# Subtracting the row maxima of attention scores on TensorE: small matmuls with a zero-stride stationary operand in place of GpSimd diagonals

### What does this kernel compute?

```python
# x: 64 images of 3x96x96; 36 patches of 16x16 each; D=256, 16 heads of 16
h = patches(x) @ tok_W.T + tok_b                      # (64, 36, 256)
h = h + attention(layernorm(h), w_qkv, w_out, b_out)  # with rope on q and k
...
gates = top2_of_softmax(router(layernorm(h)))         # 8 experts, two kept per token
for q_w, q_b, k_w, k_b, v_w, v_b, o_w, o_b, g in experts:   # 8 of them
    q, k, v = ...
    scores = einsum('bhqd,bhkd->bhqk', q, k) * scale
    p = jax.nn.softmax(scores, axis=-1)               # the row maximum is subtracted here
    o = einsum('bhqk,bhkd->bhqd', p, v)
    acc = acc + (o @ o_w.T + o_b) * g[..., None]
return h + acc
```

### What does the change do?

The subtraction becomes 32 matmuls for a pair instead of two. For each half c, each of eight head positions n and each image j of the pair, the stationary operand is one column of row maxima, 64 partitions of it, repeated 36 times by a stride of zero; the moving operand is the negative diagonal of 36 columns in bf16 (`own_row`). The row maxima are written in bf16. GpSimd's `spread_max` is gone, `subtract_maxima` waits for VectorE itself, and `reduce_max` waits for the scores of two pairs earlier before it writes its buffer again. Two matmuls with a zero operand (`clear_scores`) run once before the first stage, so that the PSUM rows that the small tiles don't write hold numbers; a memset on GpSimd makes their operand.

```diff
-        same_slot = sb("same_slot", [P, P], BF16)
+        own_row = sb("own_row", [P, T], BF16)
+        cleared = sb("cleared", [P, NH * T], BF16)
...
-        rowmax = sb("rowmax", [P, 2, 2, NH])
-        maxdiag = sb("maxdiag", [P, 2, 2, NH, T], BF16)
+        rowmax = sb("rowmax", [P, 2, 2, NH], BF16)
...
                 for c in range(2):
-                    wait(("maxdiag_ready", 2 * k + c + 1))
-                    mm(scb[:, c, 0:NH * T], same_slot[:], maxdiag[:, k % 2, c].rearrange("p h t -> p (h t)"), start=True, stop=False)
+                    wait(("max_ready", 2 * k + c + 1))
+                    for n in range(NH):
+                        for j in range(2):
+                            mm(scb[positions(j), c, n * T:(n + 1) * T], rowmax[slot(j), k % 2, c, n:n + 1].to_broadcast([SLOT, T]),
+                               own_row[slot(j)], start=(n == 0), stop=False)
+
+            def clear_scores():
+
+                for c in range(2):
+                    mm(scb[:, c, 0:NH * T], cleared[:, 0:P], cleared[:], start=True, stop=True)
...
             maxima(0, 0)
+            clear_scores()
             project_v(0, 1)
...
-            v.tensor_copy(same_slot[:], const("same_slot")).then_inc(S["tiles_ready"], 1)
+            v.tensor_copy(own_row[:], const("negdiag")).then_inc(S["tiles_ready"], 1)
...
                 if k >= 2:
-                    dve.wait_ge(S["maxdiag_ready"], 2 * (k - 1))
+                    dve.wait_ge(S["score_done"], k - 1)
...
+            g_.memset(cleared[:], 0.0).then_inc(S["tiles_ready"], 1)
...
-            def spread_max(s, p):
-
-                k = s * PAIRS + p
-                if k >= 2:
-                    pool.wait_ge(S["score_done"], k - 1)
-                for c in range(2):
-                    pool.wait_ge(S["max_ready"], 2 * k + c + 1)
-                    g_.tensor_tensor(maxdiag[:, k % 2, c], rowmax[:, k % 2, c].unsqueeze(2).to_broadcast([P, NH, T]),
-                                     const("negdiag").unsqueeze(1).to_broadcast([P, NH, T]), ALU.mult).then_inc(S["maxdiag_ready"], 1)
-
```

More of the change, by code:

```diff
@@ L56 @@
 _at = 0
-for _n, _w in (("ident", P), ("negdiag", T), ("xmask", 2), ("ones_slot", 32), ("same_slot", P), ("cos", T), ("sin", T),
+for _n, _w in (("ident", P), ("negdiag", T), ("xmask", 2), ("ones_slot", 32), ("cos", T), ("sin", T),
                ("iota", NE), ("eps", 1),
@@ L80, in constants @@
     put("ones_slot", valid[:, None] & (row[:, None] // SLOT == np.arange(32)[None] % 2))
-    put("same_slot", valid[:, None] & valid[None] & (row[:, None] // SLOT == row[None] // SLOT))
     theta = (1.0 / np.float32(10000.0) ** (np.arange(0, HD, 2, dtype=np.float32) / np.float32(HD))).astype(np.float32)
@@ L184, in build @@
             "bias_masked q_done q_cast q_prep k_done k_kept k_prep vt_done vt_ready v_done v_free_0 v_free_1 "
-            "max_mm max_ready maxdiag_ready score_done exp_done pv_done rsum_ready o_ready "
+            "max_mm max_ready score_done exp_done pv_done rsum_ready o_ready "
             "out_done out_read out_added "
@@ L195, in build @@
         block = ctx.enter_context(nc.Block())
-        NTILES = 4
+        NTILES = 5
         LAST = STEPS - 1
@@ L1261, in _ @@
             add_rope(1, 0)
-            spread_max(0, 0)
             add_rope(1, 1)
-            for p in range(1, PAIRS):
-                spread_max(0, p)
             for t in range(3):
                 split_w(2, t)
-            spread_max(1, 0)
             for s in range(1, STEPS):
                 for p in range(PAIRS):
[L1271 to L1274, removed]
                     if s == 3 and p == 0:
```

### Where does the old version spend its time?

One profiled execution on the slowest core, in us unless ns is written; L12 is line 12 of the kernel. 1 busy time (PEld: TensorE's weight loads), 2 busy tenths in 40 slices (PEclk: granted clock), 3 DMA queues, 4 the chain that ended last, 5 costly groups with the idle time before them and its releaser, 6 DMA issues.

```text
span 195.0 us, 8989 instructions; the slowest of 8 cores (190.1 to 195.0 us)
## 1 busy us (share of the span) xinstructions
PE 170.6 (87%) x3952; PEld 138.1 (71%) x3952; DVE 137.4 (70%) x306; ACT 114.5 (59%) x245; POOL 112.8 (58%) x137
## 2 busy tenths in 40 slices
PE   7879996888789788899898879989998999998980
PEld 6779874667668666678676658867877878885670
DVE  0003777558346679688999869996997896999782
ACT  3012754745596678896676466846956966662120
POOL 8200355730222127685585758999987985963921
PEclk9979999999999999999999999999999999999997
DMA  7859930000000160121200182314341003010002
GB/s 154 238 164 277 314 138 3 5 5 0 3 0 3 40 125 7 54 67 49 57 3 7 32 246 63 87 34 129 78 151 35 3 7 87 5 32 5 3 3 61
DMA packets 7061, 13.54 MB, mean 69 GB/s; under 512 B 1256, under 2 KB 2800, under 8 KB 7024
## 3 DMA queue, kind: packets, MB, share of 16 engines
q1 hardware_dynamic: 6592, 12.09, 22.1%
q10 hardware_dynamic: 432, 0.88, 1.8%
HBM read 12.67 MB, written 0.30 MB: 67 GB/s over the span
## 4 chain that ended last, share of the span: by engine, by line
PE 55%; DVE 13%; POOL 9%; DMA 8%; issue 7%; ACT 4%; ACTq 1%; DVEq 0%; POOLq 0%
PE proj L324 23%; PE scb L468 6%; POOL maxdiag L1256 5%; DMA xpix<-in_pixels 5%; PE valb L500 4%; PE scb L456 4%; PE mxb L445 3%; DVE rowmax L963 3%; PE valb L488 3%; PE proj L396 3%; DMA gate_all<-gate_dram 3%; DVE rsum L976 2%; PE valb L324 2%; POOL h L1233 2%; ACT VP L765 2%
## 5 line engine op out<-in xcount | busy, mean ns | idle before, releaser
L1256 POOL TENSOR_TENSOR maxdiag<-rowmax,ct 128x288 bf16<-128x288 f32 x72 | 47.7, 683 | 53.3 <-DVE rowmax L963 52.9
L963 DVE TENSOR_REDUCE rowmax<-mxb 128x8 f32<-128x288 f32 x72 | 29.5, 452 | 14.4 <-PE mxb L445 14.0
L976 DVE RECIPROCAL rsum<-valb 128x144 f32<-128x144 f32 x35 | 36.7, 1050 | 3.4 <-PE valb L488 3.1
L774 ACT ACTIVATE probs<-scb 128x576 f32<-128x576 f32 x36 | 23.5, 652 | 26.2 <-PE scb L468 26.1
L324 PE MATMUL proj<-x_hi,w_hi 128*128 128x288 f32 x84 | 27.5, 328 | 3.0 <-DVE gated L1012 0.9
L1247 POOL TENSOR_TENSOR w_lo<-wx,w_hi 128x512 fp32r<-128x512 f32 x21 | 26.5, 1278 | 0.0
L954 DVE TENSOR_SCALAR KM<-kf,ct 128x288 bf16<-128x288 f32 x36 | 23.6, 695 | 4.1 <-ACT kf L712 3.2
L324 PE MATMUL proj<-x_lo,w_hi 128*128 128x288 f32 x84 | 24.8, 295 | 0.0
L468 PE MATMUL scb<-QM,kf 32*36 32x72 f32 x1152 | 24.6, 222 | 0.1
L324 PE MATMUL proj<-x_hi,w_lo 128*128 128x288 f32 x84 | 24.6, 293 | 0.0
L324 PEld LDWEIGHTS proj<-x_hi,w_hi 128*128 128x128 f32 x84 | 15.7, 187 | 9.1 <-issue 4.0
(11 more groups left out here) (164 smaller groups left out, 315.1 us busy)
## 6 DMA issues: line engine op xcount, KB each, us to landing
wx<-in_wqkv SPq DMA_DIRECT2D x15, 256.0 KB, 3.1
wx<-in_wqkv SPq DMA_DIRECT2D x3, 768.0 KB, 10.7
wo<-in_wout SPq DMA_DIRECT2D x8, 256.0 KB, 4.3
gate_all<-gate_dram SPq DMA_DIRECT2D x8, 144.0 KB, 3.5
w<-in_w_attn SPq DMA_DIRECT2D x2, 512.0 KB, 5.5
xpix<-in_pixels ACTq DMA_DIRECT2D x1, 432.0 KB, 9.5
tokw<-in_tok_W SPq DMA_DIRECT2D x1, 384.0 KB, 7.5
ct<-in_table SPq DMA_DIRECT2D x1, 375.0 KB, 9.4
```

Of the source, the lines that this page charges most:

```text
L774: act_f(probs[:, k % 2].rearrange("p c h t -> p c (h t)"), scb[:, :, 0:NH * T], ACT.Exp, scale=HD ** -0.5)\
L963: v.tensor_reduce(rowmax[:, k % 2, c], mxb[:, c, 0:NH * T].rearrange("p (h t) -> p h t", t=T), AX, ALU.max)\
L976: v.reciprocal(rsum[:, k % 2], (bank[2] if at_end else valb[k % 2])[:, HT:2 * HT]).then_inc(S["rsum_ready"], 1)
L1256: g_.tensor_tensor(maxdiag[:, k % 2, c], rowmax[:, k % 2, c].unsqueeze(2).to_broadcast([P, NH, T]), const("negdiag").unsqueeze(1).to_broad ...
```

### How fast was the old version?

| | before |
|---|---|
| median of three runs | 196.13 us (196.08 to 196.53) |
| the profiled execution's own time | 197.1 us |
| its span on the slowest core | 195.0 us (190.1 to 195.0 over the cores) |
| busy: TensorE, VectorE, ScalarE, GpSimd | 170.6, 137.4, 114.5, 112.8 us |
| TensorE instructions: matmuls, weight loads | 3952, 3952 |
| granted clock, mean of a core | 0.983 to 0.998 |
| the subtraction's matmuls, line 456, 72 of them | 16.2 us busy |
| the diagonals on GpSimd, line 1256, 72 of them | 47.7 us busy |

### What happened to the run time?

New time over old: 1.077, so slower.

The kernel became slower: 211.79 us, the median of four runs (210.09 to 213.25), against 196.11 us, also of four. The ratio is 1.077, with a 95% interval of 1.069 to 1.086.

A forecast was written before the change was run, and what follows sets the result against it. The prediction took TensorE's own stream to bound the kernel from the second stage on. 196.1 us plus 6.5 for small matmuls, plus 1.5 for instructions and clearing, minus 6 back from GpSimd gave 198.1 us, between 194 and 204.

The forecast's parts named there:

- Projections and small matmuls bound the kernel from the second stage on.: From the second stage on, TensorE's own stream bounds the kernel; per pair subtractions 0.26, maxima 0.25, scores 0.50, values 0.40 us.
- 32 small matmuls take 0.40 to 0.50 us in place of 0.26 us, 4.5 to 7.7 us in all, taken as 6.5.: Subtraction in 32 pairs of the eight expert stages: each pair grows by 0.14 to 0.24 us; 6.5 us taken.
- 1.5 us more for 60 added TensorE instructions in each of 36 pairs and for the clearing.: Added cost, in all pairs, of the extra TensorE instructions and of clearing: 1.5 us in total.
- About 6 us come back from GpSimd: 3 in the first stage, 1.3 in the last, 1.5 between.: Removing GpSimd's diagonals from the chain between row maxima and scores, and from scattered waits, returns some 6 us.
- 7.6 us, in 20 places: TensorE's recorded idle until one of GpSimd's diagonals, read as the whole wait that could go.
- strongest case for a faster kernel: Small matmuls run at 12.5 ns and all 7.6 us of idle goes: 4.5 us paid, 7.6 won, 193.0 us.
- The sum.: Whole kernel: 196.1 + 6.5 + 1.5 - 6 = 198.1 us; slower with chance 0.59.

### Why was the prediction wrong?

The forecast was 198.1 us, between 194 and 204; measured were 211.79 us. The direction was right. The main cause of the measured slowdown is that TensorE waits for its own program: the change adds 30 matmuls and 30 weight loads to each of 36 pairs of images, and TensorE then stands still 12.6 us a core (0.8 us before), each time where a block of 256 of its instructions begins. At all 107 such stops of the eight cores a packet of 16,384 bytes in the instruction queue had landed 1.17 to 1.61 us before TensorE went on. With the change's subtraction untouched and as many TensorE instructions taken out of scores and values, at nearly unchanged matmul time, the idle was 1.3 us and the span's median over the cores 193.4 us in place of 208.4 us.

**Projections and small matmuls bound the kernel from the second stage on.** Right in the main. In the kernel after, a pair of a late stage is subtraction, maxima, scores, values and projections without a gap, except for the idle at block starts. The forecast read this from one late pair, though: between 95 and 131 us the chain of the kernel before runs over VectorE, a DMA and GpSimd, as in

```profile
107.58 5.45 DMA gate_all<-gate_dram
...
121.78 1.43 POOL maxdiag L1256 x2
```

TensorE's matmuls wait only 3.7 us in that stretch, so it changes little.

**32 small matmuls take 0.40 to 0.50 us in place of 0.26 us, 4.5 to 7.7 us in all, taken as 6.5.** The price of a pair was right, at the upper end: 0.50 us in every late pair at full clock, 15.6 ns each, the rate of the other bf16 tiles and not that of the cheapest f32 ones. That is 0.24 us a pair, 8.6 us if all 36 pairs pay it, where the forecast counted 32 (7.7 us). It is not the zero stride: with a contiguous stationary operand it was 0.50 us as well. It isn't proportional to the number of matmuls either: 16 of 72 columns took 0.37 us and 4 of 288 took 0.35 us, both above the 0.26 us of the two wide ones. What sets those two values was not tried.

**"1.5 us more for 60 added TensorE instructions in each of 36 pairs and for the clearing."** This is the step that failed. No row was given for the price. The added idle alone was 11.8 us (12.6 less 0.8), and it does not grow in step with the instructions: 3952 matmuls (the kernel before) have 0.8 us of idle, 4026 have 1.1 us, 4458 have 6.1 us, 5034 have 12.6 us; the kernel before with 30 spare one-column matmuls a pair (5032 in all, in pairs 0.24 us longer than those of the change) has 7.8 us. In the stretch where core 4 stops most often TensorE enters eight blocks one behind the other, from 116.64 to 148.52 us, which is 31.9 us for seven, 4.6 us for each: that is how fast its program came there. A late pair of the kernel before has 204 matmuls and weight loads (lines 456, 445, 468, 500, 488 and the projections) in 0.26 + 0.25 + 0.50 + 0.40 + 0.28 + 1.79 = 3.48 us, 4.4 us for 256 instructions; one of the kernel after has 264 in 3.72 us, 3.6 us for 256. The first need is nearly met, the second is not.

The packets show why. In the kernel after, none of the 312 packets of eight cores starts before TensorE has entered the block ahead of the packet's own: it starts 0.2 to 5.9 us later, in the median 1.2 us, is under way for 1.0 us, and its block is entered at the earliest 1.17 us after it has ended. (In the kernels that stop less, some packets start up to 1.2 us before that moment.) So a block takes about 3.7 us to come, an estimate from 1.2 and 1.0 us and the 1.5 us, in the median, from a packet's end to the end of a stop; a late pair leaves 3.6 us for a block. The start comes later where other DMA traffic is heavy: after 1.1 us in the median for the 225 packets with the DMA engines under 2% busy in the 1.5 us after the block before was entered, and after 2.4 us for the 46 with them over 60% busy. The packet behind the longest stop of core 4, 2.58 us at 156.20 us, started only at 156.61 us, 4.35 us after TensorE had entered the block before. That the traffic causes the delay was not tried; it is read from these times alone.

The Trainium skill has this in two places. "Advanced Engine Details and Errata", section ISA Cache, gives a line of 16 KB, or 256 instructions, and says that there are only two lines, beside a size of 128 KB on TensorE; this case's trace agrees with the line's size, in packets of 16,384 bytes and stops at about multiples of 126 weight loads, and fits two lines, as each packet of the kernel after starts only after the block before its own is entered. "Runtime: NRT & Kernel Launch", section Instruction fetch mechanics, says that the cost of crossing a 16 KiB boundary is "mostly hidden"; that holds for the kernel before (0.8 us in 31 packets), and not for the kernel after, where 13 stops in a core take 12.6 us. There the measurement decides.

**The clock was not in the sum.** The granted clock stayed at 1.00, 2.4 GHz, over the whole middle of the kernel before on the core of its page; three of its cores have 3.4 us at half of that in the first 35 us. In the kernel after seven of eight cores have 3.4 to 13.6 us at half, 1.2 GHz, ahead of the end; the one of core 4 at 158 us begins in the idle of a late block. The table by stretches of core 4 (us, busy time and count of TensorE's matmuls, its weight loads, VectorE, ScalarE and GpSimd, granted clock, DMA share, GB/s):

```profile
155.00:158.80 3.80, 1.22 (x70) 1.00 (x71) 1.38 (x4) 1.18 (x3) 0.60 (x1) 0.90 0.20 14
158.80:163.80 5.00, 5.00 (x71) 4.10 (x72) 1.37 (x2) 2.07 (x4) 0.00 (x0) 0.50 0.01 3
```

and its chain of waits:

```profile
156.20 2.58 issue
158.78 0.70 PE scb L475 x14
159.48 0.64 PE valb L507 x32
160.12 0.48 PE valb L495 x8
160.60 3.18 PE proj L323 x12
```

A late block, 2.58 us, is followed by projections of 3.18 us in place of 1.79 us. The low stretches near 72 us follow idle in which TensorE also waits for ScalarE, and three cores of the kernel with four wide subtractions a pair have one there too, so the late blocks are not their only cause. The kernel with the change's subtraction and fewer instructions in scores and values has no such stretch ahead of the end in any core. Between the change and that kernel the cores' median span differs by 15.0 us; 11.3 us of it is idle, 2.2 us the cheaper scores, values and sums (0.06 us a pair), and the remaining 1.5 us is put down to the clock. That is an estimate by what is left over; the projections above alone lost 1.4 us in one core. "TensorE: Matmul & The Clock Gate" of the Trainium skill, section What's actually happening, lists 1.2 GHz as the level of an idle TensorE; in these rows it follows idle.

**About 6 us come back from GpSimd: 3 in the first stage, 1.3 in the last, 1.5 between.** Right in kind, too large in its parts. From the spans' medians the estimate is 3.5 us with four wide subtractions and 5.7 us with fewer instructions in scores and values (8.6 us for the subtraction and 0.5 us for idle, less 2.2 us of cheaper scores, values and sums, and less 1.2 us that the span grew). The second stage's scores start at 51.6 us before, and at 50.3 and 50.1 us in these two kernels: 1.3 and 1.4 us from the first stage, not 3. From the last stage's first scores to the end it is 18.8 us before, and 18.9 and 18.7 us in these two, so nothing shows there beyond what the longer subtraction takes. The forecast had also read "7.6 us, in 20 places" as TensorE's idle until a diagonal, and let all of it go in its strongest case for a faster kernel. That row adds the weight loads (3.9 us in 10 places) and the matmuls, which sat through the same waits; the matmuls alone, in us, times and longest us:

```profile
PE scb L456 <- POOL maxdiag L1256: 3.6, 10, 0.9
```

So 3.6 us of idle in 10 places was there to be won directly, and that case stood on twice as much.

**The sum.** 8.6 + 11.8 + 1.5 - 5.7 = 16.2 us, as between the median spans of the cores; the two small terms are what the experiments left over, so this closes by the way they were found, while 11.8 us was measured by itself and 8.6 us is a measured price times 36 pairs. Without the late blocks and the clock 196.1 + 8.6 - 5.7 gives 199 us, and with 3.5 us in place of 5.7 it gives 201.2 us; both lie inside the forecast range.

### What carries over to other kernels?

- Count TensorE's instructions for each stretch, not only its columns: here 256 instructions (126 to 128 matmuls with their weight loads; an f32 matmul counts double) in 4.4 us ran almost without idle, and in 3.6 us did not; where other DMA traffic was heavy, the next block came later still. Small tiles that look cheap, 15.6 ns each, can cost more by their number than by their run time.
- Idle on TensorE that nothing releases, at equal distances counted in weight loads, points to late program and not to a dependency; the times of the packets in the instruction queue confirm it. Here fewer, longer matmuls in the scores and values cured it, with the new small ones untouched.
- Idle before an instruction group that is summed over matmuls and weight loads counts one wait twice: the 7.6 us in 20 places before line 456 were 3.6 us in 10 waits of the matmuls.
- 47.7 us taken off GpSimd, which held 9% of the chain, brought back 3.5 to 5.7 us by estimate; TensorE's matmuls had waited 3.6 us for it.

### What did the runs show of the hardware?

- The loading of TensorE's program has a limit that can bind: with 240 of a pair's 264 instructions in 1.93 us, blocks of 256 came up to 2.6 us late, and 12.6 us were lost in 208 us.
- In the kernel after, the packet of a block started 0.2 to 5.9 us after TensorE had entered the block before it (median 1.2 us), was under way for 1.0 us in the median, and its block was never entered sooner than 1.17 us after the packet's end (312 packets of eight cores).
- A stationary operand read with a stride of zero cost no more than a contiguous one (0.50 us for 32 either way, the contiguous one in a single run).
- Subtractions of the same columns took 0.26 us as 2 full-height matmuls of 288 columns, 0.35 us as 4 of 64x36 tiles and 288 columns, 0.37 us as 16 of 72 columns, and 0.50 us as 32 of 36.
- 30 spare matmuls of one column took 0.37 us of TensorE, 12 ns each, as much as the value matmuls of 36 columns in f32 (32 in 0.40 us).
